# Two attention layers of an audio tower, taken tile by tile with the heads inside, in one fixed order of steps

**Trace summary.** The page is one execution under the profiler, slowest core; times in us unless marked ns, Lnnn a source line. Parts: engine busy times, 40 slices in busy tenths (PEclk is TensorE's granted clock), DMA queues, the critical chain, the costliest instruction groups (busy, mean ns, idle before and its releaser), DMA issues. The chain is left out here.

```text
span 3045.4 us, 45618 instructions
## 1 busy us (share of the span) xinstructions
PE 2257.6 (74%) x12080; PEld 1578.7 (52%) x12080; DVE 2096.0 (69%) x8099; ACT 1514.7 (50%) x3235; POOL 1832.9 (60%) x1780
## 2 busy tenths in 40 slices
PE   4958989897476677757666667766656887789997
PEld 2635666565355555545545555544544555554443
DVE  4235556554588888868888888878865877347775
ACT  1524646365354455535555445544444666056664
POOL 0007757676777777767777777777770333047775
PEclk8969989798687888778788888877787899589998
DMA  3003323343333333333333333333331000000000
GB/s 68 12 3 110 112 80 111 87 115 102 100 104 106 104 104 103 103 89 103 104 106 105 104 103 96 104 103 106 102 101 61 5 6 4 2 1 0 0 0 20
DMA packets 88602, 224.27 MB, mean 74 GB/s; under 512 B 30237, under 2 KB 35512, under 8 KB 88114
## 3 DMA queue, kind: packets, MB, share of 16 engines
q0 software_dynamic: 73728, 201.42, 23.2%
q1 hardware_dynamic: 14219, 19.96, 2.6%
q10 hardware_dynamic: 422, 0.16, 0.0%
HBM read 210.49 MB, written 1.53 MB: 70 GB/s over the span
## 5 line engine op out<-in xcount | busy, mean ns | idle before, releaser
L1611 POOL DMA_INDIRECT arena<-in_tables,idx x1536 | 1516.0, 987 | 762.6 <-issue 448.7
L399 PE MATMUL psum<-QKb,q_slot 128*125 128x512 f32 x384 | 260.6, 766 | 356.1 <-PEq L397 355.9
L427 PE MATMUL psum<-att,v_b 125*17 125x125 f32 x3392 | 477.0, 290 | 10.6 <-PEq L424 9.4
L832 ACT ACTIVATE arena<-arena,vals 125x128 f32<-125x128 f32 x1536 | 463.6, 396 | 19.8 <-ACTq L828 19.8
L1241 DVE CUSTOM_DVE_ANT_0 arena<-arena,q_cur 125x128 f32<-125x128 f32 x1536 | 338.9, 285 | 182.0 <-DMA arena<-in_tables,idx 180.7
L414 PE MATMUL psum<-ident,att 125*125 125x125 f32 x1696 | 292.9, 305 | 167.5 <-PEq L408 163.4
L414 PEld LDWEIGHTS psum<-ident,att 125*125 125x125 f32 x1696 | 250.0, 211 | 264.8 <-issue 253.8
L458 PE MATMUL psum<-arena,ident 125*125 125x128 f32 x3072 | 372.8, 282 | 9.8 <-PEq L456 9.8
L427 PEld LDWEIGHTS psum<-att,v_b 125*17 125x17 f32 x3392 | 322.2, 104 | 110.2 <-issue 30.7
L458 PEld LDWEIGHTS psum<-arena,ident 125*125 125x125 f32 x3072 | 364.2, 196 | 18.5 <-issue 15.1
L1629 POOL TENSOR_TENSOR att<-att 128x500 f32<-128x500 f32 x192 | 238.2, 1244 | 202.3 <-POOLq L1628 202.0
(11 more groups left out here) (192 smaller groups left out, 3452.2 us busy)
## 6 DMA issues: line engine op xcount, KB each, us to landing
arena<-in_tables,idx POOLq DMA_INDIRECT x1536
arena<-in_W SPq DMA_DIRECT2D x2, 2048.0 KB, 10.4
q_slot<-QKb SPq DMA_DIRECT2D x64, 46.9 KB
o_cm<-o_half SPq DMA_DIRECT2D x128, 23.4 KB
q_slot<-q_slot SPq DMA_DIRECT2D x64, 46.9 KB
sums<-o_half SPq DMA_DIRECT2D x128, 1.5 KB
out<-h_tok SPq DMA_DIRECT2D x4, 312.5 KB
arena<-in_x SPq DMA_DIRECT2D x5, 186.5 KB
```

Of the source, the lines that this page charges most:

```text
L399: pe.matmul(bank[first][0:ROWS, :], lhsT, KTb[:, 0:512], start=True, stop=True)
L427: ins = pe.matmul(bank[BANK_O][0:VW, ROWS * (i % 3):ROWS * (i % 3 + 1)], v_b[:, h, c, :], pt[n % 2][:, ROWS * c:ROWS * (c + 1)], start=(c ...
L832: ins = act.activation(up, up, ACT.Copy, scale=vals[:, k:k + 1])
L1611: pool.indirect_dma_start(out=G[:, c, r, :], out_offset=None, in_=t["tables"], in_offset=bass.IndirectOffsetOnAxis(ap=idx[p][:, k:k + 1], ...
```

**Starting point.**

| | before |
|---|---|
| median of 3 runs | 3066.59 us |
| lowest, highest run | 3058.52, 3066.7 us |
| the profiled execution, its own time | 3047.52 us |
| its span | 3045.4 us |
| PE busy | 2257.6 us (74%) |
| DVE busy | 2096.0 us (69%) |
| ACT busy | 1514.7 us (50%) |
| POOL busy | 1832.9 us (60%) |
| indirect DMAs on POOL (line 1611) | 1536, 1516.0 us busy |

**Reference program.**

```python
h = tok(x)                       # 5-frame patches @ W + b, relu, batch norm
h = h + attn0(norm(h))           # 8 heads of 16; rope; causal, every third key hidden; softmax; @ Wo
h = h + ffn0(norm(h))            # product keys: per token and head 2x top 8 of 128, top 8 of the 64 pairs,
                                 # then 64 rows of w_down and w_up per token:
    x = gelu(einsum('nd,nhkd->nhk', q_tok, w_down)); vals = x * softmax(best_s)
    out = einsum('nhk,nhkd->nd', vals, w_up)
h = h + attn1(norm(h))           # 3-tap conv, 8 heads, softmax over the top 16 of 746 keys; @ w_o
h = h + ffn1(norm(h))            # 8 experts, all dense: sum over i<2 of W2.gelu(W1.(x*top_p[i])), exact gelu
```

**Patch.** Attention of both layers takes a tile (125 queries) with its eight heads inside, in place of a head with its six tiles. The query slots hold one tile with all heads, three slots in place of four, filled by eight DMAs each. The eight outputs of a tile stand side by side in one bank (heads at partitions 0, 32, 64, 96, in two column groups); the tile is turned, divided by its sums, turned back, projected and added by itself, and normed and ranked by itself. `o_cm`, `sums`, `spread` and the DMAs into them go. One order of steps, k = -10 to 197, holds ranking, mixing, layer 0 of all sequences (`ticks0`), the projections and layer 1 of sequences 0 to 2 (`ticks1`). Only layer 0's first 10 items are ahead of it. Layer 0's scores have two banks in place of three. The four up sums of a tile are added in the bank, and the stream is read and written once for them in place of four times. Norm, router and gates of the experts' input are made per sequence, those of sequences 0 to 2 beside layer 1, and the output is stored per group of 500 tokens. The engines meet once, ahead of the experts. The loops of attention and experts are written out on PE and DVE.

```diff
-            tiles = range(0 if place == FIRST else -1, 0 if place == AFTER else TPB)
-            return [(i, k - PIECES * i - 4) for i in tiles if 0 <= k - PIECES * i - 4 <= 9]
-        def rank_step(k, place):
-            i, r = divmod(k, PIECES)
-            return [] if place == AFTER or (place == LAST and i == TPB - 1) else [(i, r)]
-        BESIDE0 = ((1, 0, 14), (2, 16, 30), (3, 32, 46))
...
+        ITEMS0 = TILES * B
+        TICKS0 = ITEMS0 + 8
+        TICKS1 = TILES + 6
+        K_FIRST, K_END = -10, 8 * (NT - 1) + 14
+        SOLO = 10
+        C_STEPS = range(-1, 52)
+        K_TILE1 = -2
+        TICKS_TILE1 = range(18, 24)
+        def ticks0(k):
+            if k < K_TILE1:
+                return range(SOLO + k - K_FIRST, SOLO + k - K_FIRST + 1)
+            if k == K_TILE1:
+                return TICKS_TILE1
+            j, n, total = k - C_STEPS.start, len(C_STEPS), TICKS0 - TICKS_TILE1.stop
+            return range(TICKS_TILE1.stop + total * j // n, TICKS_TILE1.stop + total * (j + 1) // n) if j < n else range(0)
+        def k_project(b):
+            return 8 * (TPB * b + TPB - 1) + 13
+        D_STEPS = 48
+        def ticks1(b, k):
+            j = k - k_project(b) - 2
+            return range(TICKS1 * j // D_STEPS, TICKS1 * (j + 1) // D_STEPS) if 0 <= j < D_STEPS else range(0)
+        def rank_step(k):
+            g, r = divmod(k - K_FIRST, PIECES)
+            return [(g, r)] if 0 <= g < NT else []
+        def mix_steps(k):
+            return [(g, k - 8 * g - 4) for g in range(NT) if 0 <= k - 8 * g - 4 <= 9]
+        def project_steps(k):
+            return [(b, k - k_project(b)) for b in range(B) if 0 <= k - k_project(b) <= 2]
...
-                    s = h % Q_SLOTS
-                    zero = DH * ((h + 1) % H)
-                    sp.wait_ge(slot_free[s], 1)
-                    sp.sem_inc(slot_free[s], -1)
-                    sp.dma_start(q_slot[s][DH * h:DH * (h + 1), :],
-                                 q_slot[s][zero:zero + DH, :]).then_inc(slot_loaded[s], 16)
...
-                    for f in range(2):
-                        sp.wait_ge(o_here, 1)
-                        sp.sem_inc(o_here, -1)
-                        sp.dma_start(o_cm[DH * h:DH * (h + 1), bass.ds(b * T_PAD + HALF_PAD * f, HALF_PAD)],
-                                     o_half[0:DH, f, :]).then_inc(o_moved[f], 16)
...
+            def load_queries(s):
+                slot, i, par = s % Q_SLOTS, s % TPB, s // TPB % 2
+                if i == 0:
+                    sp.wait_ge(qk_ready, 1)
+                    sp.sem_inc(qk_ready, -1)
+                sp.wait_ge(slot_free[slot], 1)
+                sp.sem_inc(slot_free[slot], -1)
                 for h in range(H):
...
-                        load(h + Q_SLOTS)
-            with sp.Fori(0, B) as b:
-                heads(b)
-            with sp.Fori(0, B - 1) as b:
-                heads(b)
+                    rows = slice(DH * h, DH * (h + 1))
+                    sp.dma_start(q_slot[slot][rows, ROWS * h:ROWS * (h + 1)],
+                                 QK[rows, par, 0, ROWS * i:ROWS * (i + 1)]).then_inc(slot_loaded[slot], 16)
+            for s in range(2 * NT - TPB):
...
+            def finish_turn(bk):
+                pe.wait_ge(osb_ready, 1)
+                pe.sem_inc(osb_ready, -1)
+                take(bk)
+                for f in range(2):
+                    ins = pe.transpose(bank[bk][0:ROWS, C * f:C * (f + 1)], o_sb[:, f, :], ident[:, :])
+                ins.then_inc(o_turned, 1)
+            def finish_back(bk):
+                pe.wait_ge(otok_ready, 1)
+                pe.sem_inc(otok_ready, -1)
+                take(bk)
+                pe.transpose(bank[bk][:, 0:ROWS], o_tok[:, :], ident[0:ROWS, 0:ROWS]).then_inc(oT_here, 1)
+            def finish_out(layer, bk):
+                w_o, b_row = (a0w[:, 5, :], rows1[:, 1, :]) if layer == 0 else (a1w[:, 3, :], rows1[:, 3, :])
+                pe.wait_ge(oT_ready, 1)
+                pe.sem_inc(oT_ready, -1)
+                take(bk)
+                dst = bank[bk][0:ROWS, 0:C]
+                pe.matmul(dst, oT[:, :], w_o, start=True, stop=False)
+                pe.matmul(dst, ones_row[:, :], b_row, start=False, stop=True).then_inc(out_ready, 1)
...
+            def rank_piece(k):
+                for g, r in rank_step(k):
+                    if r == 0:
+                        rank_turn(g)
+                    if r in (1, 3):
+                        rank_queries(r // 3)
+                    if r in (2, 4):
+                        rank_scores(r // 4)
             def pk_sum(c):
-                pe.wait_ge(usum_free, 1)
-                pe.sem_inc(usum_free, -1)
+                if c == 0:
+                    pe.wait_ge(usum_free, 1)
+                    pe.sem_inc(usum_free, -1)
                 pe.wait_ge(up_ready, 1)
                 pe.sem_inc(up_ready, -1)
                 for r in range(RING):
                     ins = pe.matmul(sum_bank, ident[0:ROWS, 0:ROWS], G[0:ROWS, c, r, C:2 * C],
-                                    start=(r == 0), stop=(r == RING - 1))
-                ins.then_inc(usum_ready, 1)
...
+            def tick0(n):
+                if 1 <= n <= ITEMS0:
+                    transposes(0, n - 1, n == 1)
+                if 2 <= n <= ITEMS0 + 1:
+                    values(0, (n - 2) // H, n - 2, n - 2 == ITEMS0 - 1)
+                if n + 1 < ITEMS0:
+                    scores(0, (n + 1) // H, n + 1)
+                for tile in ended(n, 3, ITEMS0):
+                    if tile:
+                        finish_turn(BANK_F)
+                for tile in ended(n, 4, ITEMS0):
+                    if tile:
+                        finish_back(BANK_F)
+                for tile in ended(n, 5, ITEMS0):
+                    if tile:
+                        finish_out(0, BANK_F)
+                for f in range(2):
+                    for b in projecting0(n, 2 + f):
+                        turn_part(xn_0, f, BANK_F)
+                for j in range(8):
+                    for b in projecting0(n, 4 + j):
+                        project0_part(b, j, BANK_F)
+                for b in projecting0(n, 12):
...
-            def finish0(b):
-                pe.wait_ge(dve_ready, 1)
-                pe.sem_inc(dve_ready, -1)
-                for i in range(TPB):
-                    ins = pe.matmul(bank[1 + i // 4][:, ROWS * (i % 4):ROWS * (i % 4 + 1)], spread[:, i, :],
-                                    sums[:, ROWS * b:ROWS * (b + 1)], start=True, stop=True)
-                ins.then_inc(mm_ready_v, 1)
-                pe.wait_ge(dve_ready, 1)
...
+            for k in range(K_FIRST, K_END):
+                b1 = max(0, (k - 55) // TILES)
+                early = ticks0(k)
+                for j, n in enumerate(early):
+                    tick0(n)
+                    if j == 0:
+                        sums_piece(k)
+                late = ticks1(b1, k) if k >= 55 else range(0)
+                for j, n in enumerate(late):
+                    if n == 0:
+                        scores(1, NT + TPB * b1, 0)
+                    tick1(b1, n)
+                    if j == 0:
+                        sums_piece(k)
+                    tick1_end(n, BANK_Y)
+                    if b1:
+                        prepare(b1 - 1, n, BANK_Y)
+                if not early and not late:
...
+            def finish_divide(bk):
+                dve.wait_ge(o_turned, 1)
+                dve.sem_inc(o_turned, -1)
+                o = bank[bk][0:ROWS, 0:2 * C].rearrange("p (h e) -> p h e", e=QUAD)
+                settle(dve.reciprocal(o_rec[:, :], o[:, :, DH]))
+                settle(dve.tensor_tensor(o_tok[:, :].rearrange("p (h d) -> p h d", h=H), o[:, :, 0:DH],
+                                         o_rec[:, :].unsqueeze(2).to_broadcast([ROWS, H, DH]), ALU.mult))
+                dve.sem_inc(bank_free[bk], 1)
+                dve.sem_inc(otok_ready, 1)
+            def finish_add(tile, bk):
+                dve.wait_ge(out_ready, 1)
+                dve.sem_inc(out_ready, -1)
+                settle(dve.tensor_tensor(h_of(tile), h_of(tile), bank[bk][0:ROWS, 0:C], ALU.add))
+                dve.sem_inc(bank_free[bk], 1)
...
-            def pk_add(c, n):
+            def pk_add(g):
                 dve.wait_ge(usum_ready, 1)
                 dve.sem_inc(usum_ready, -1)
-                dve.sem_inc(ring_free[c], 1)
-                h_n = h_tok[:, bass.ds(n, 1), :].rearrange("p a c -> p (a c)")
-                dve.tensor_tensor(h_n, h_n, sum_bank, ALU.add).then_inc(usum_free, 1)
...
-            def attention_out():
-                dve.reciprocal(sums[:, :], sums[:, :]).then_inc(dve_ready, 1)
-                for j in range(NT // 4):
-                    dve.wait_ge(mm_ready_v, 1)
-                    dve.sem_inc(mm_ready_v, -1)
-                    o_j = o_cm[:, GROUP * j:GROUP * (j + 1)]
```

(208 more changed lines are left out.)

1482 lines of the change are left out of this document (639 added, 843 removed).

**Outcome.** Slower: a run takes 3.6% more time than it did.

The kernel became slower: 3174.35 us in the median of 4 runs (3166.74 to 3186.96), against 3066.64 us for the kernel before; the ratio is 1.0359, with a 95% interval from 1.032 to 1.0398. The profiled executions took 3174.37 us (span 3172.5) and 3047.52 us (span 3045.4); the spans are 127.1 us apart, the medians 107.7, since the profiled execution of the kernel before ran 19 us under its median. What follows compares the two profiled executions.

What follows compares the result with a forecast made beforehand. GpSimd's gathers were taken to bound the long middle, 82 us for each of 24 tiles. Earlier start 90, stalls -15 and tail 75 sum to 150 us less, of 3066.6: 2916 us, range 2850 to 2990.

Steps and rivals of the forecast that it cites:

- What bounds the middle: From first to last gather: GpSimd's gathers set the time, 82 us for each of 24 tiles, and the change does not shorten them.
- The earlier start: Before the first gather: 24 of sequence 0's 48 layer 0 items stay ahead; first gather at 130 to 140 us, some 90 earlier.
- The stalls: GpSimd's waits once gathers have begun: 100 us in place of 85, as more work falls on TensorE; -15 us back.
- The tail: After the gathers, to the end of the span: 65 + 15 + 15 - 20 = 75 us less.
- The last projection: In the tail: 15 us of it go, as much as of the store.
- the output, norm, router and gates: Between layer 1 and the experts: only one sequence's share, about 35 us, stays; 65 us less.
- the store: At the end of the span: 15 us of it go.
- Finishing inside layer 1 of the last sequence: In the tail: finishing tiles inside layer 1 gives back about 20 us of the gain.
- The rival for a slower kernel: Layer 0: TensorE limits 53 steps, 14 us against about 10; layer 1 steps grow 0.5 us; about 3180 us; chance 0.07 slower.

**Why the prediction was wrong.**

**What bounds the middle: right for the kernel before, not for the kernel after.** The prediction said that GpSimd's gathers set the pace, 82 us a tile, and that nothing in the change makes them cheaper. The gap between two gathers was 448.7 us in sum before and 458.0 after, their busy time 1516.0 and 1498.4 us. Where nothing else holds the ring, with three score banks and without layer 0's projections and finishing, a tile took 83 us again. But in the kernel as changed the gathers no longer set the pace: VectorE had waited 180.7 us for them before and waited 2.8 us after.

**The earlier start: right, but worth less than it was taken for.** The first gather was put at 130 to 140 us and came at 129.9, 98.5 us earlier. Of these only 43.5 us were left one tile later (267.6 against 311.1 us). The ring holds one tile; its first group comes free only when the mixing steps reach it, some ten steps on, and those steps carried layer 0's items at 13 to 14 us a step. With layer 0 made quick (projections and finishing left out, three banks) the second tile began at 213.8 us, 97 us before the 311.1.

**The stalls: this step failed.** The prediction put 100 us of ring waits (GpSimd waiting for a free place for its gathers) in place of 85; there were 339 us, 194 beside layer 0 and 145 beside layer 1. That is 238 us of the 277 by which the sum missed the profiled spans; the tail is 53 more. It had looked at how busy TensorE was (22.96 of 25 us) and had priced the finishing, the projections and the heavy tiles as load on TensorE. Load does not account for the loss: in layer 1 of the last sequence the 48 items, with the finishing and one more sequence's experts' input among them, kept VectorE busy 194.39 us in place of 182.18 and TensorE 218.01 in place of 182.78, and took 300.3 us in place of 226.7. With the same work in another order they took 255.9. VectorE's waits at the divide and the add alone were 67.4 us of that stretch: most of the time went into waits of the engines for each other.

**The main cause is the finishing of each tile, as a chain of seven small pieces over three engines (copy, turn, divide, turn back, copy, project, add), put into queues that each engine works off in order, and spread over four ticks (turns of the attention pipeline).** In layer 1 the divide and the add wait at the head of VectorE's tick for a piece that TensorE had behind the transposes, the values and the memory's sums; the transposes in their turn wait for VectorE's last result. VectorE waited 190 us at these two lines in the kernel, at about 1165 us for example 4.80 us for 0.8 us of work of TensorE. With nothing else changed than TensorE doing these pieces ahead of the transposes, the waits fell to 57 us and the time from 3174 to 3085 us, the ratio to the kernel before, run beside each, from 1.036 to 1.011. This is shown for layer 1, where the order was changed; in layer 0 it was not. With only the sums moved behind the pieces it was 3151 us, in one run. The Trainium skill, page "PSUM — Partial Sum Buffer", section "Engine vs sequencer instructions", says that the queues of ScalarE, VectorE and GpSimdE are strict first in, first out, and that matmuls start and complete in program order. By that rule a piece of 0.8 us costs what stands ahead of it, and the traces agree: moving these pieces gave 89 of the 127 us between the profiled spans.

**Layer 0 took back the whole of the earlier start, and 42.8 us more.** Seven tiles beside it took 757.4 us in place of 616.1, with 174 items beside them in place of 144, since part of sequence 0 had moved there; tile 7's first gather came at 887.3 us in place of 844.5. Part of the early start was thus only work put off. Without the projections of sequences 1 to 3, which run through one bank in eight parts, each waiting for VectorE to empty it, the same tiles took 699.1 us. With three banks for the scores again and without the finishing they took 593.0. The look-ahead alone, two banks in place of three in the kernel before, made that kernel 52 us slower (ratio 1.018), 44 of them in these seven tiles. The finishing takes the third bank: that the look-ahead was the price of finishing by tile is seen in the diff, where bank 3 goes from the scores to the finishing. The share of the finishing itself in layer 0 was not measured, nor how much of it is TensorE's work and how much waiting. The same page of the Trainium skill, section "PSUM bank collisions raise a hardware error", wants accesses guarded by bank and quadrant and not by address, so these pieces cannot simply move into free columns of a bank in use; no run here shows that.

**The tail, from the last gather to the end: three terms near, one not.** The last projection gave 14.6 us (15 forecast), the output, norm, router and gates 66.8 us (65), the store 12.0 us (15). Finishing inside layer 1 of the last sequence was to cost 20 us; the stretch grew by 73.6, the experts' input of the sequence before it included. With the pieces first in TensorE's tick it grew by 29.2, so this term was missed for the same reason. In all the tail gave 22 us in place of 75.

**The rival for a slower kernel came close, in part by luck.** The prediction named one, with a chance of 0.07: two score banks and the finishing chains in TensorE's order make TensorE the limit of layer 0, at 14 us a step in place of about 10, layer 1's steps grow by 0.5 us, and the time is about 3180 us. Measured were 13.5 us a step (757.4 / 56) in place of 11.0, 0.8 us more in layer 1 (1540.1 against 1433.7 us for 136 steps) and 3174 us. Its terms, 210 and 70 us on top of 2916, make 3196 and not 3180; the loss beside layer 0 was smaller than its term, those beside layer 1 and in the last sequence larger. Its reason was half right, the two banks and the chains in TensorE's order. But TensorE was busy 604.23 of the 757.4 us, 80% as before (495.69 of 616.1), so it was not at its limit there. What had not been counted is how often an engine would have to wait for a piece queued behind other work: seven pieces a tile, 48 tiles, and 24 projection parts.

Not settled: about 60 us beside layer 1, which are there with the finishing pieces first; VectorE's own busy time grew by 46.6 us in that stretch, and no run took that work out. An even spread of the items over the steps, which was to remove them, made the kernel with the pieces first 35 us slower.

**What to carry to other kernels.**

When a batch of work at the end of a stage is cut into small pieces and laid into the steps of a pipeline, price each piece by what stands ahead of it in the queue of each engine on its way, not by its own duration. Put the piece that another engine waits for directly behind what feeds the critical engine, and ahead of what waits for that engine's last result. An earlier start of a bounded stage is worth only what its buffers let through: look for the step at which the first buffer comes free again. A bank taken from the look-ahead is a cost of its own, to be measured alone.

**What was not expected of the hardware.**

Nothing of the chip itself. A gather took 946 ns in the median before and 949 after (942 the shortest in both), and the gap to the next was 0.30 us in most of them (448.7 us for 1469 gaps before, 458.0 for 1467 after). The eight small DMAs for each query slot, 384 in all in place of 384 others for queries, clearing and outputs, show as no wait of TensorE for a slot beside layer 0 (267 to 887 us), and with layer 0 made quick its tiles kept GpSimd's pace.
